# The mask's real and imaginary parts in two planes of a row, instead of alternating

**Profile.** One profiled execution on the slowest core, in us unless ns is written; L12 is line 12 of the kernel. 1 busy time (PEld: TensorE's weight loads), 2 busy tenths in 40 slices (PEclk: granted clock), 3 DMA queues, 4 the chain that ended last, 5 costly groups with the idle time before them and its releaser, 6 DMA issues.

```text
span 2521.1 us, 67542 instructions
## 1 busy us (share of the span) xinstructions
PE 2344.1 (93%) x24762; PEld 2212.8 (88%) x24762; DVE 2119.0 (84%) x5567; ACT 2258.7 (90%) x3440; POOL 2106.5 (84%) x1920
## 2 busy tenths in 40 slices
PE   3999999999899999999989999999998999999997
PEld 2898998989889989999988899989988989899896
DVE  5788888888788888888878888888887888888886
ACT  5899999999799999999969999999997999999993
POOL 3789899888588898889858889898985888889984
PEclk9999999999899999999989999999999999999999
DMA  6577676676467667767647667676774667667672
GB/s 219 169 226 215 214 233 217 212 233 208 160 196 227 219 212 231 224 206 234 214 147 219 214 219 218 222 223 207 230 218 151 213 218 228 213 216 228 213 221 53
DMA packets 286161, 525.87 MB, mean 209 GB/s; under 512 B 16777, under 2 KB 150281, under 8 KB 285705
## 3 DMA queue, kind: packets, MB, share of 16 engines
q1 hardware_dynamic: 285832, 521.55, 66.0%
HBM read 486.41 MB, written 35.07 MB: 207 GB/s over the span
## 4 chain that ended last, share of the span: by engine, by line
PE 58%; ACT 17%; DVE 9%; issue 9%; DMA 4%; POOL 2%; SPq 1%; DVEq 0%; ACTq 0%; POOLq 0%
PE IS L729 18%; PE WR L687 11%; PE QT L687 8%; PE IS L687 6%; PE WR L753 6%; ACT squares L418 5%; ACT wT L424 5%; ACT expT L435 4%; DVE expT L1008 4%; PE IS L849 3%; PE IS L878 2%; ACT wT L429 2%; DMA z_rows<-zrow 2%; DMA zspread<-z_rows 2%; PE IS L859 2%
## 5 line engine op out<-in xcount | busy, mean ns | idle before, releaser
L546 POOL TENSOR_TENSOR qsum<-squares 128x1152 f32<-128x1152 f32 x352 | 742.8, 2110 | 99.5 <-ACT squares L418 99.3
L418 ACT ACTIVATE squares<-raw 128x2304 f32<-128x2304 f32 x352 | 743.0, 2111 | 12.1 <-POOL qsum L546 12.1
L552 POOL TENSOR_TENSOR wT<-wT,expT 128x768 f32<-128x768 f32 x352 | 645.4, 1834 | 106.0 <-ACT expT L435 104.9
L435 ACT ACTIVATE expT<-expT,negk 128x384 f32<-128x384 f32 x1056 | 638.8, 609 | 44.7 <-DVE negk L1013 42.3
L1008 DVE CUSTOM_DVE_ANT_0 expT<-QT,wT 128x384 f32<-128x384 f32 x1056 | 529.5, 551 | 106.5 <-ACT wT L429 81.7
L424 ACT ACTIVATE wT<-QT,tiny 128x1152 f32<-128x1152 f32 x352 | 428.5, 1217 | 61.0 <-PE QT L687 58.5
L729 PE MATMUL IS<-En,sig_even 128*128 128x193 f32 x2304 | 424.7, 334 | 27.7 <-DVE prod L1057 26.9
L687 PE MATMUL QT<-cst,qsum 128*128 128x128 f32 x3168 | 412.0, 276 | 23.7 <-POOL qsum L546 17.0
L729 PEld LDWEIGHTS IS<-En,sig_even 128*128 128x128 f32 x2304 | 372.3, 190 | 55.4 <-issue 54.3
L429 ACT ACTIVATE wT<-wT 128x1152 f32<-128x1152 f32 x352 | 410.9, 1167 | 11.1
L687 PEld LDWEIGHTS QT<-cst,qsum 128*128 128x128 f32 x3168 | 361.0, 143 | 30.0 <-issue 17.6
(11 more groups left out here) (161 smaller groups left out, 3151.7 us busy)
## 6 DMA issues: line engine op xcount, KB each, us to landing
raw<-L_knowledge_mask SPq DMA_DIRECT2D x352, 1152.0 KB, 7.2
zspread<-z_rows SPq DMA_DIRECT2D x344, 193.0 KB, 3.4
z_rows<-zrow SPq DMA_DIRECT2D x344, 96.5 KB, 3.1
dft<-dft_table SPq DMA_DIRECT2D x1, 1152.0 KB, 16.4
xall<-x SPq DMA_DIRECT2D x1, 576.0 KB
out<-xall SPq DMA_DIRECT2D x1, 576.0 KB, 4.9
cst<-consts_table SPq DMA_DIRECT2D x1, 516.0 KB
xall<-x SPq DMA_DIRECT2D x1, 480.0 KB
```

The lines of the kernel that those rows point to most:

```text
L418: eng.activation(squares[:, :, :], raw[:, j % RAW, :, :], ACT.Square).then_inc(squares_ready, 1)
L435: e = eng.activation(a, a, ACT.Exp, bias=negk[:, j % 4, k:k + 1], accum_out=zsum[:, j % 4, k:k + 1])
L546: eng.tensor_tensor(qsum[:, j % 2, :, :], v[:, :, :, 0], v[:, :, :, 1], ALU.add).then_inc(qsum_ready, 1)
L552: eng.tensor_tensor(w[:, 0:2, :], w[:, 0:2, :], e[:, 0:2, :], ALU.mult)
```

**Timings so far.**

| what | value |
|---|---|
| measured time, median of 3 | 2539.75 us (2537.77 to 2540.37) |
| the profiled execution's own time, and its span | 2522.91 us, 2521.1 us |
| busy: PE, ACT, DVE, POOL | 2344.1, 2258.7, 2119.0, 2106.5 us (93%, 90%, 84%, 84%) |
| granted TensorE clock, mean | 0.987 |
| chain that ended last, by engine | PE 58%, ACT 17%, DVE 9%, issue 9% |
| DMA | 525.87 MB, 209 GB/s; masks 352 loads of 1152 KB |
| VectorE, En from raw (L1022) and Et from IS (L1032), 128x579 each | 758 and 759 ns |
| ScalarE, squares of raw, 128x2304 | 2111 ns |

**Task.**

```python
sig  = fft(x)                                        # along S; half = S // 2 + 1 = 193
mask = softmax(abs(knowledge_mask), axis=-2) * exp(1j * angle(knowledge_mask))
prod = sig[:, :, None] * conj(sig)[:, None]
corr = mean(irfft(prod[..., :half]), axis=-1)
sm   = einsum('bics,jcst->bijct', sig, mask)
tm   = einsum('bjct,jcst->bjcs', sig, mask)
smearA = irfft((sig[:, None] * sm)[..., :half])
smearB = irfft((sig[:, :, None] * tm[:, None])[..., :half])
entangled = cos(pol) * smearA + sin(pol) * smearB
mix  = exp(-0.5 * ((corr - mean_i) / std_i) ** 2)
y    = sum(mix * entangled + (1 - mix) * x[:, :, None], axis=2) / N
```

**Change tried.** The host lays each row of the mask out as 384 real parts followed by 384 imaginary parts, where before they alternated. The loads move the same bytes in the same number; the operations, their sizes and their order are the same. The instructions that read one part now read it with a stride of one float where it was two: the twelve transposes of raw in a tile, the two products En, and the sum of the squares. The squares are made over the whole tile as before.

```diff
+def planes(mask):
+
+    v = mask.view(np.float32).reshape(N, C, S, S, 2)
+    return np.ascontiguousarray(np.moveaxis(v, 4, 3)).reshape(N, C, S, 2 * S)
...
-        raw = sb("raw", P, RAW, SCH, 2 * S)
-        squares = sb("squares", P, SCH, 2 * S)
+        raw = sb("raw", P, RAW, SCH, 2, S)
+        squares = sb("squares", P, SCH, 2, S)
...
-                eng.dma_start(raw[:, j % RAW, :, :],
+                eng.dma_start(raw[:, j % RAW, :, :, :].rearrange("p m r t -> p m (r t)"),
                               masks[l][j, n].rearrange("(m p) f -> p m f", p=P)).then_inc(raw_loaded[j % RAW], 16)
...
-                eng.activation(squares[:, :, :], raw[:, j % RAW, :, :], ACT.Square).then_inc(squares_ready, 1)
+                eng.activation(squares[:, :, :, :], raw[:, j % RAW, :, :, :], ACT.Square).then_inc(squares_ready, 1)
...
-                v = squares[:, :, :].rearrange("p m (t r) -> p m t r", r=2)
-                eng.tensor_tensor(qsum[:, j % 2, :, :], v[:, :, :, 0], v[:, :, :, 1], ALU.add).then_inc(qsum_ready, 1)
+                eng.tensor_tensor(qsum[:, j % 2, :, :], squares[:, :, 0, :], squares[:, :, 1, :], ALU.add).then_inc(qsum_ready, 1)
...
-                v = raw[:, j % RAW, :, :].rearrange("p m (t r) -> p m t r", r=2)
+                v = raw[:, j % RAW, :, ri, :]
...
-                        last = turn(bank[:, a:a + n], v[0:n, m, k * P:(k + 1) * P, ri])
+                        last = turn(bank[:, a:a + n], v[0:n, m, k * P:(k + 1) * P])
...
-                v = raw[:, j % RAW, :, :].rearrange("p m (t r) -> p m t r", r=2)
-                eng.scalar_tensor_tensor(En[:, j % 2, 0, :, :], v[:, :, 0:HALF, 0], TINY, WN, ALU.add, ALU.mult)
-                eng.tensor_tensor(En[:, j % 2, 1, :, :], v[:, :, 0:HALF, 1], WN, ALU.mult).then_inc(En_ready, 1)
+                v = raw[:, j % RAW, :, :, 0:HALF]
+                eng.scalar_tensor_tensor(En[:, j % 2, 0, :, :], v[:, :, 0, :], TINY, WN, ALU.add, ALU.mult)
+                eng.tensor_tensor(En[:, j % 2, 1, :, :], v[:, :, 1, :], WN, ALU.mult).then_inc(En_ready, 1)
...
-                a = a.view(np.float32)
+                a = planes(a)
```

**After the run.** Change in run time: +3.0%.

| | before | after |
|---|---|---|
| measured time, median of 4 runs | 2538.76 us (2532.0 to 2540.37) | 2612.67 us (2598.03 to 2628.51) |
| ratio, 95% interval | | 1.0298 (1.0234 to 1.0361) |
| span of the profiled execution | 2521.1 us | 2613.1 us |
| busy: PE, ACT, DVE, POOL | 2344.1, 2258.7, 2119.0, 2106.5 us | 2296.5, 2255.7, 2194.4, 2289.8 us |
| chain that ended last: PE, ACT, POOL | 58%, 17%, 2% | 19%, 19%, 18% |

The change made the kernel 3% slower. First the timeline of the kernel after, mid-layer, as in the earlier trace rows: start us, busy us, engine, line, count.

A forecast was written before the change was run, and what follows sets the result against it. TensorE, busy 526.67 of 550 us, was taken to set the pace, with ScalarE's 518.60 the next floor. Taking 15 us off each of four stages and a few at layer changes, about 65 us, gave 2475 us, between 2430 and 2530.

The forecast's parts named there:

- The weight loads: TensorE's 128x128 weight loads of raw: 204 ns from interleaved, 143 from contiguous; six loads 0.80 us against 0.55.
- VectorE's own reads and ScalarE's squares should keep their times: VectorE's reads of the mask and ScalarE's squaring were expected to take as long as before, without gain or loss.
- the sum of 65 us: Whole kernel: 15 us off each of the four stages and a few at the changes of layer, about 65 us.
- the strongest rival: GpSimd's sum of squares rises from 2110 to 2751 ns at the contiguous rate; time ends near 2600 us; chance slower 0.08.
- The rival's way to the end: GpSimd's sum gains 0.64 us x 352 = 226 us of work, making GpSimd the slowest engine, near 2600 us; chance 0.08.
- 176 us on TensorE's path: TensorE's two bursts of raw loads per tile: 0.50 us saved, over 352 tiles an estimated 176 us of its path.

**Why the prediction was wrong.**

The main cause of the loss: GpSimd's sum of the two squares rose from 2110 to 2650 ns when its operands no longer lay side by side, and about half of that loss, by an estimate, reached the end by holding up 40 tiny instructions of VectorE; the other half, as far as the profiles show, by GpSimd's own longer queue of work. The kernel went from 2538.76 to 2612.67 us, a ratio of 1.0298. With the two squares side by side again, though raw stays in planes, the sum took 2109 ns and the kernel 2533.6 us; with the sum cut to 900 of 1152 elements, which takes 2113 ns, it took 2527.19 us; with the sum left slow and those 40 instructions, which make group means, replaced by a reduction that GpSimd doesn't hold up (and that leaves out their factor 1/12), 2549.04 us.

1. **The weight loads: right.** The prediction read TensorE's price of the stride from loads of the same shape, 204 against 143 ns, and from bursts of six, 0.80 against 0.55 us. After the change raw loads in 143 ns and its burst takes 0.55 us.

2. **The step "VectorE's own reads and ScalarE's squares should keep their times", and GpSimd's sum with them in the sum of 65 us: failed for GpSimd.** VectorE (758 to 757 ns for En) and ScalarE (2111 to 2112 ns) did keep theirs. The sum's 190 us stand nowhere in the 65 us: they were carried as the strongest rival, with a chance of 0.08 and no reason why the contiguous rate should not apply. Rows of the kernel before showed that it would: GpSimd's two products for wT, from contiguous operands, take 1834 ns for 768 elements, which the prediction had read, and 600 for 193:

```profile
L554 POOL TENSOR_TENSOR wT<-wT,expT 128x193 f32<-128x193 f32 x352 | 211.3, 600 | 0.0
```

That is a line of 2.146 ns per element plus 186 ns, and 1152 elements on it make 2658 ns. The old sum, at 2110, lay 548 ns under its contiguous neighbours, and 2650 is what it became. With both operands at stride two and 132 bytes apart, and so each added to a wrong partner, 1136 elements took 3152 ns: it was the neighbourhood, not the stride, that had made it fast.

3. **The rival's way to the end: half right.** It priced the sum at 2751 ns and the end near 2600 us, on the ground that GpSimd becomes the slowest engine. In the kernel after GpSimd is busy 491.76 of 550 us in mid-layer, so it isn't the queue that everything waits in. Part of the loss goes by VectorE: its group means (128x32, 40 times) always last until an instruction of GpSimd ends, before the change the one under way, after it in 25 of 40 cases the third one, and rose from 773 to 2460 ns, 67.5 us in all. With a reduction in their place, 186 ns, the ratio to the time before fell from 1.0298 to 1.0071, with the sum still at 2654 ns. That takes off 91 us of this work of VectorE's, more than the change had added, since the kernel before had 30.9 us of it; 2.27 points of the ratio came back, about 58 us. In proportion (67.5 / 91) the added part of the stall is worth an estimate of 43 us.

   The slower sum cost an estimate of 81 to 92 us in all, the 74 us of the loss and the 7 to 18 us of gain from TensorE that step 4 gives, so the stall is about half of it. The rest looks like the rival's own way: with the reduction in place GpSimd is the fullest engine, at 519.23 of 550 us, and holds 30% of the chain that ended last, where it held 2% before. No run separates this rest further, and another VectorE instruction with two inputs in SBUF (128x384, 24 times) was held up too, 1050 ns after 618, and 1540 with the reduction. That the rival's 2600 us lie near the 2612.67 measured is in part luck.

   The prediction didn't look for instructions that share something with GpSimd; the Trainium skill's page "GPSIMD Engine Reference", section "1. Specifications", says that GpSimd's SBUF interfaces are shared with VectorE, in contention with instructions in a 2-port mode or with two SBUF inputs. The traces agree: the form with two SBUF inputs stalls (2721 ns), the reduction with one doesn't (186 ns); the form with a constant does (2460 ns, where an instruction of its form takes 0.18 us at the start of the kernel, before GpSimd has work), though no row shows in which mode it ran.

4. **The step "about 65 us" from TensorE: failed as well.** The prediction put 176 us on TensorE's path, capped it by ScalarE's 518.60 of 550 us and kept half of what was left. With the sum cut to 900 elements, so that it took its old time, and the loads at 143 ns, the kernel gained 0.27% (0.10 to 0.45%), about 7 us. TensorE's busy time fell by 72 us (2344.1 to 2272.1), not by 176, and little of that reached the end. The busy share had been read as the limit: TensorE was at 526.67 of 550. But the freed time came back in part as waits for VectorE (31.4 to 56.8 us for Et), and some of VectorE's as waits for ScalarE (81.7 to 95.5) and for transfers (33.3 to 53.7), while ScalarE did no more in the 550 us than before (518.54 against 518.60). That the engines wait for each other in a ring is the reading of these waits, which no run tested. The group means' stall, 1214 ns in that run against 773, took back some more: 17.7 us, worth an estimate of 11 us at the rate of step 3 (58 / 91), so that the lighter loads alone would be worth some 18. What the lighter TensorE would be worth in a kernel with no such stall wasn't tried.

5. **The size of the miss.** Forecast 2475 us, between 2430 and 2530; measured 2612.67. Of the 137.67 us between them, an estimate of 65 - 7 = 58 us is the gain from TensorE that didn't come (47 with the 18 us of step 4), and the rest, 80 to 91 us, is the slower sum, an estimate of 43 us of it by the stall. TensorE's lower granted clock, in the mean 0.975 after 0.987, isn't the price of the light loads: with the sum cut to 900 elements it was 0.987 again, on the same loads.

**What to carry to other kernels.**

A change of layout is priced at every reader, and a row that lies well under its neighbours' rate (2110 where they make 2658) says that the old layout is a help there. Before the busy share of an engine is called the limit, look at what it waits for and what waits for it: on four engines between 84 and 93% busy, weight loads that take an estimate of 0.5 us less per tile on the busiest were worth 0.27% of the time. And look for the short instructions of VectorE that end with GpSimd's: a longer GpSimd instruction cost 40 of them 67.5 us here, and another form, the reduction, took that away.

**What was not expected of the hardware.**

- GpSimd adds two float32 operands at 1.83 ns per element where they are neighbours in memory, 2.30 where both are contiguous in separate planes, and 2.77 at stride two and 132 bytes apart. The Trainium skill's page "Advanced Engine Details and Errata", section "SBUF Cachelines", says that accesses which stay in one 16-byte line run at full performance and that a different line for each access costs. The order of the three numbers agrees with that; no run here separates lines from other causes.
- VectorE's 128x32 group means took 186 ns as a reduction and up to 4123 ns in the form with a constant, in the run where the sum took 3152 ns.
- ScalarE writes or reads 2304 squares in 2111 ns when both sides are in order, and needs 2368 when it writes alternating from planes, 2383 when it reads alternating and writes planes.
